# A transformer block stage with another attention value, another second norm and constant matmuls before the norms' spread

## The diff under test

The semaphores and tiles are renamed to fit. In the order of a block:

- ScalarE takes, per chunk, the key's two activations before the query's.
- The value becomes `ratio - ratio * 1/(1 + q * Ksum/eps)` with `ratio = KV/Ksum`: four operations on one column on VectorE, a logarithm that reads `q` with a scale and a bias of 1, and one VectorE pass per chunk instead of four (one for the denominator, three for the value).
- TensorE starts the centring of `h` for the first norm after the fourth query chunk, not the third. ScalarE does all four activations, then a table load, then the four squares.
- `gain` and `shift` of both norms move from ScalarE to VectorE.
- The second norm adds `out` to `h` on VectorE, takes the mean by one matmul with `c.mean`, and subtracts it on VectorE; the centring matmuls of `h` and `out` go. Variance matmuls of the first two chunks move into the feed-forward loop.
- `fill()` is a matmul of constants, 512 columns, into a bank that nobody reads: two before each wait for `rstd`, and two more around the last mean of the second norm.

```diff
@@ tensor
+                def fill():
+                    nc.tensor.matmul(bank[1][:], c.mean, c.square, start=True, stop=True)
                 def spread_rstd(m):
+                    fill()
+                    fill()
                     pe.wait_ge(rstd_done, m + 1)
...
-                    pe.wait_ge(q_made, 4 * i + 3)
+                    pe.wait_ge(q_made, 4 * i + 4)
                     for j in range(NCH):
...
-                    def centre_out(j):
-                        pe.wait_ge(out_done, 4 * i + j + 1)
-                        nc.tensor.matmul(p_cen[1][j][:], centre[:], out[j % 2][:], start=False, stop=True).then_inc(cen_done, 1)
+                    def mean_of(j):
+                        pe.wait_ge(added, 4 * i + j + 1)
+                        nc.tensor.matmul(p_mean[j][:], c.mean, h[:, ch(j)], start=True, stop=True).then_inc(mean_done, 1)
...
-                        if k == 2 and j:
-                            centre_out(j - 1)
-                        if k == 3:
-                            if j >= 2:
-                                pe.wait_ge(copied, 8 * i + 4 + j - 1)
-                            nc.tensor.matmul(p_cen[1][j][:], centre[:], h[:, ch(j)], start=True, stop=False)
-                    for j in range(NCH - 1):
-                        variance(2 * i + 1, j)
-                    centre_out(NCH - 1)
+                        if k == 3 and j:
+                            mean_of(j - 1)
+                        if k == 0 and j >= 2:
+                            variance(2 * i + 1, j - 2)
+                    variance(2 * i + 1, NCH - 2)
+                    fill()
+                    mean_of(NCH - 1)
+                    fill()
                     variance(2 * i + 1, NCH - 1)
                     spread_rstd(2 * i + 1)
@@ scalar
                 def inverse_root(m):
-                    nc.scalar.preload_act_table_set("natural_log_exp_and_others")
...
                     def logarithm(j):
-                        act.wait_ge(den_ready, 4 * i + j + 1)
-                        nc.scalar.activation(inv[:, ch(j)], low[:, ch(j)], ACT.Ln).then_inc(log_done, 1)
+                        nc.scalar.activation(inv[:, ch(j)], q[:, ch(j)], ACT.Ln, scale=ratio[:, 4:5],
+                                             bias=1.0).then_inc(log_done, 1)
...
-                    activate(0)
-                    activate(1)
-                    for j in range(2, NCH):
+                    for j in range(NCH):
                         activate(j)
-                        square(2 * i, j - 2)
-                    square(2 * i, NCH - 2)
-                    square(2 * i, NCH - 1)
+                    nc.scalar.preload_act_table_set("natural_log_exp_and_others")
+                    for j in range(NCH):
+                        square(2 * i, j)
                     inverse_root(2 * i)
                     nc.scalar.preload_act_table_set("gelu_apprx_tanh_and_others")
-                    gain_and_shift(2 * i, part(i, "ln1_s"), part(i, "ln1_b"))
...
                     finish(NCH - 1)
+                    nc.scalar.preload_act_table_set("natural_log_exp_and_others")
                     square(2 * i + 1, NCH - 2)
                     square(2 * i + 1, NCH - 1)
                     inverse_root(2 * i + 1)
-                    gain_and_shift(2 * i + 1, part(i, "ln2_s"), part(i, "ln2_b"))
@@ vector
+                def add_out(i, j):
+                    dve.wait_ge(out_done, 4 * i + j + 1)
+                    dve.wait_ge(hidden, 16 * i + FF * (j + 1))
+                    nc.vector.tensor_tensor(h[:, ch(j)], h[:, ch(j)], out[j % 2][:], ALU.add).then_inc(added, 1)
+                def less_mean(i, j):
+                    dve.wait_ge(mean_done, 4 * i + j + 1)
+                    nc.vector.tensor_tensor(h[:, ch(j)], h[:, ch(j)], p_mean[j][:], ALU.subtract).then_inc(centred, 1)
...
                         nc.vector.tensor_tensor(h[:, ch(j)], h[:, ch(j)], p_rstd[j][:], ALU.mult).then_inc(scaled, 1)
+                        dve.wait_ge(scaled, 4 * m + j + 1)
+                        nc.vector.tensor_scalar(h[:, ch(j)], h[:, ch(j)], gain, shift, ALU.mult, ALU.add).then_inc(shifted, 1)
...
+                    nc.vector.tensor_scalar(ratio[:, 4:5], total[:, 0:1], 1e6, None, ALU.mult).then_inc(over_eps, 1)
+                    nc.vector.tensor_scalar(ratio[:, 0:1], total[:, 0:1], 1e-30, None, ALU.max).then_inc(ratio_step, 1)
+                    nc.vector.reciprocal(ratio[:, 1:2], ratio[:, 0:1]).then_inc(ratio_step, 1)
+                    nc.vector.tensor_tensor(ratio[:, 2:3], total[:, 1:2], ratio[:, 1:2], ALU.mult).then_inc(ratio_step, 1)
+                    nc.vector.tensor_scalar(ratio[:, 3:4], ratio[:, 2:3], -1.0, None, ALU.mult).then_inc(ratio_made, 1)
...
+                        nc.vector.tensor_scalar(v[:, ch(j)], inv[:, ch(j)], ratio[:, 3:4], ratio[:, 2:3], ALU.mult,
+                                                ALU.add).then_inc(v_made, 1)
```

More of the change, by code:

```diff
@@ L1207, in stage_blocks @@
         sums, total = st.sb("sums", P, 2, NCH), st.sb("total", P, 2)
+        ratio = st.sb("ratio", P, 5)
         var, root, half, rstd = [st.sb(n, P, NT) for n in "var root half rstd".split()]
@@ L1211, in stage_blocks @@
         p_var = (bank[0], bank[7])
-        p_cen = (bank[4:8], [bank[5 + j % 2] for j in range(NCH)])
+        p_cen, p_mean = bank[4:8], [bank[5 + j % 2] for j in range(NCH)]
         p_rstd = bank[4:8]
@@ L1220, in part @@
                 at += cols
[L1222 to L1229, removed]
+        (w_even, w_odd, centre_made, signs, projected, k_low, q_low, k_exp, q_exp, k_one, q_one, k_used, q_made,
+         v_used, summed_up, over_eps, ratio_step, ratio_made, log_done, inverted, v_made, attended, activated, cen_done,
+         centred, added, mean_done, squared, var_done, var_read, rlog, rroot, newton, rstd_done, spread, scaled,
+         shifted, hidden, hid_made, summed, out_done) = [st.sem(n) for n in (
+             "w_even w_odd centre_made signs projected k_low q_low k_exp q_exp k_one q_one k_used q_made v_used "
+             "summed_up over_eps ratio_step ratio_made log_done inverted v_made attended activated cen_done centred added "
+             "mean_done squared var_done var_read rlog rroot newton rstd_done spread scaled shifted hidden "
+             "hid_made summed out_done").split()]
         w_in = (w_even, w_odd)
@@ L1285, in centre_attention @@
                         pe.wait_ge(activated, 4 * i + j + 1)
-                        nc.tensor.matmul(p_cen[0][j][:], centre[:], low[:, ch(j)], start=False, stop=True).then_inc(cen_done, 1)
-                    pe.wait_ge(q_made, 4 * i + 3)
+                        nc.tensor.matmul(p_cen[j][:], centre[:], low[:, ch(j)], start=False, stop=True).then_inc(cen_done, 1)
+                    pe.wait_ge(q_made, 4 * i + 4)
                     for j in range(NCH):
-                        nc.tensor.matmul(p_cen[0][j][:], centre[:], h[:, ch(j)], start=True, stop=False)
+                        nc.tensor.matmul(p_cen[j][:], centre[:], h[:, ch(j)], start=True, stop=False)
                     attend(0)
@@ L1339, in square @@
                 def square(m, j):
-                    act.wait_ge(copied, 4 * m + j + 1)
+                    act.wait_ge(centred, 4 * m + j + 1)
                     nc.scalar.activation(sq[:, ch(j)], h[:, ch(j)], ACT.Square).then_inc(squared, 1)
                 def inverse_root(m):
-                    nc.scalar.preload_act_table_set("natural_log_exp_and_others")
                     act.wait_ge(var_read, m + 1)
@@ L1348, in inverse_root @@
                     nc.scalar.activation(root[:], root[:], ACT.Exp, scale=-0.5).then_inc(rroot, 1)
[L1350 to L1353, removed]
                 nc.scalar.preload_act_table_set("natural_log_exp_and_others")
@@ L1364, in _ @@
                                              bias=minus[i % 2][:, 1:2]).then_inc(k_low, 1)
+                        act.wait_ge(k_low, 4 * i + j + 1)
+                        nc.scalar.activation(lowk[j % 2][:], lowk[j % 2][:], ACT.Exp, scale=-1.0).then_inc(k_exp, 1)
                         act.wait_ge(projected, 12 * i + 3 * j + 2)
@@ L1367, in _ @@
                                              bias=minus[i % 2][:, 0:1]).then_inc(q_low, 1)
-                        act.wait_ge(k_low, 4 * i + j + 1)
-                        nc.scalar.activation(lowk[j % 2][:], lowk[j % 2][:], ACT.Exp, scale=-1.0).then_inc(k_exp, 1)
                         act.wait_ge(q_low, 4 * i + j + 1)
@@ L1383, in activate @@
                         nc.scalar.activation(low[:, ch(j)], bank[j][:], ACT.Gelu_apprx_tanh, bias=part(i, "bo")).then_inc(activated, 1)
+                    act.wait_ge(over_eps, i + 1)
                     logarithm(0)
@@ L1404, in finish @@
                         if j >= 2:
-                            act.wait_ge(cen_done, 8 * i + 4 + j - 1)
+                            act.wait_ge(added, 4 * i + j - 1)
```

(32 more changed lines are left out.)

## The program it belongs to

```python
def _layernorm(x, scale, bias):                      # EPS_LN = 1e-06
    m = jnp.mean(x, axis=-1, keepdims=True)
    v = jnp.mean(jnp.square(x - m), axis=-1, keepdims=True)
    return (x - m) * jax.lax.rsqrt(v + EPS_LN) * scale + bias

def _block(x, p):                                    # EPS_Z = 1e-06
    residual = x
    q = jnp.einsum('nld,da->nla', x, Wq) + bq        # k and v alike
    ...
    Q = jax.nn.elu(q) + 1.0
    K = jax.nn.elu(k) + 1.0
    KV = jnp.einsum('nsh,nsh->nh', K, v)
    Ksum = jnp.sum(K, axis=1)
    Z = 1.0 / (Q * Ksum[:, None, :] + EPS_Z)
    V = Q * KV[:, None, :] * Z
    attn = jax.nn.gelu(jnp.einsum('nla,ad->nld', V, Wo) + bo)
    x = _layernorm(attn + residual, ln1_s, ln1_b)
    residual = x
    h = jax.nn.gelu(jnp.einsum('nld,df->nlf', x, Wf1) + bf1)      # F = 512
    ff = jax.nn.gelu(jnp.einsum('nlf,fd->nld', h, Wf2) + bf2)
    x = _layernorm(ff + residual, ln2_s, ln2_b)
    return (x, None)
```

## Baseline

| | before |
|---|---|
| median of three runs | 10004.74 us (10004.04 to 10012.23) |
| the profiled execution | 9996.79 us, span 9994.8 us |
| TensorE matmul busy, whole span | 8446.2 us (85%) |
| VectorE busy, whole span | 7766.9 us (78%) |
| ScalarE busy, whole span | 5840.0 us (58%) |
| the stage of blocks | 1246 to 1964 us of the span |
| in it: TensorE / VectorE / ScalarE busy | 630.88 / 265.66 / 372.27 of 718.00 us |
| in it: granted TensorE clock | 0.88 of full |

### Profiler output for the unedited kernel

The page is one execution under the profiler, slowest core; times in us unless marked ns, Lnnn a source line. Parts: engine busy times, 40 slices in busy tenths (PEclk is TensorE's granted clock), DMA queues, the critical chain, the costliest instruction groups (busy, mean ns, idle before and its releaser), DMA issues. The chain is left out here.

```text
span 9994.8 us, 146761 instructions
## 1 busy us (share of the span) xinstructions
PE 8446.2 (85%) x27550; PEld 4583.5 (46%) x27550; DVE 7766.9 (78%) x50195; ACT 5840.0 (58%) x36431; POOL 0.2 (0%) x4
## 2 busy tenths in 40 slices
PE   6879588825888888888888888888888888888887
PEld 5763445413444444444444444444444444444442
DVE  4543333367888888888888888888888888888884
ACT  2113155414667666667666667666666666666661
POOL 0000000000000000000000000000000000000000
PEclk8779688858999999999999999999999999999998
DMA  0000000000000000000000000000000000000000
GB/s 26 0 17 0 8 8 10 6 0 23 26 18 18 18 18 18 26 18 18 18 18 18 26 18 18 18 18 18 26 18 18 18 18 23 21 18 18 18 10 11
DMA packets 22070, 165.23 MB, mean 17 GB/s; under 512 B 5742, under 2 KB 10134, under 8 KB 12246
## 3 DMA queue, kind: packets, MB, share of 16 engines
q1 hardware_dynamic: 17803, 152.03, 3.9%
q10 hardware_dynamic: 3403, 4.59, 0.1%
HBM read 154.50 MB, written 2.11 MB: 16 GB/s over the span
## 5 line engine op out<-in xcount | busy, mean ns | idle before, releaser
L1867 PE MATMUL scan_carr<-top_constants 128*128 128x512 f32 x12288 | 5779.5, 606 | 0.0
L1867 PEld LDWEIGHTS scan_carr<-top_constants 128*128 128x128 f32 x12288 | 2179.1, 191 | 1959.6 <-issue 1959.6
L1863 PE MATMUL scan_carr<-scan_hist,top_constants 128*128 128x32 f32 x4096 | 836.8, 287 | 794.1 <-DVE scan_hist L2007 794.1
L1860 PEld LDWEIGHTS scan_carr<-top_constants 128*128 128x128 f32 x4096 | 778.4, 190 | 1048.7 <-issue 1048.7
L1863 PEld LDWEIGHTS scan_carr<-scan_hist,top_constants 128*128 128x128 f32 x4096 | 609.2, 188 | 1021.2 <-DVE scan_hist L2007 1021.2
L1908 ACT ACTIVATE scan_in_act<-scan_to_act 128x16 f32<-128x16 f32 x2048 | 344.1, 168 | 992.9 <-DVE scan_to_act L1976 992.9
L2007 DVE SCALAR_TENSOR_TENSOR scan_hist<-scan_rec,scan_ug 128x32 f32<-128x32 f32 x2048 | 393.5, 192 | 451.6 <-ACT scan_rec L1920 367.5
L1895 ACT ACTIVATE scan_to_dve<-scan_to_act 128x16 f32<-128x16 f32 x2048 | 344.1, 168 | 680.4 <-DVE scan_to_act L1961 680.4
L1860 PE MATMUL scan_carr<-top_constants 128*128 128x32 f32 x4096 | 623.6, 234 | 69.3 <-PEq L54 69.3
L1961 DVE TENSOR_TENSOR_SCAN scan_to_act<-scan_power 128x48 f32<-128x48 f32 x2048 | 546.1, 267 | 103.5
L1974 DVE TENSOR_TENSOR scan_pairs<-scan_to_dve,scan_units 128x32 f32<-128x32 f32 x4096 | 579.1, 183 | 0.0
(11 more groups left out here) (624 smaller groups left out, 13995.3 us busy)
## 6 DMA issues: line engine op xcount, KB each, us to landing
scan_rows<-recurrence_rows SPq DMA_DIRECT2D x64, 2048.0 KB, 7.0
l_packed<-in_L_attn SPq DMA_DIRECT2D x8, 774.5 KB, 4.2
top_constants<-in_constants SPq DMA_DIRECT2D x1, 2239.0 KB, 10.9
l0f_w<-in_L_ffn_W SPq DMA_DIRECT2D x1, 2048.0 KB
l0f_w<-in_L_ffn_W ACTq DMA_DIRECT2D x1, 2048.0 KB
mod_w<-in_L_wmod SPq DMA_DIRECT2D x4, 384.0 KB, 4.8
l0a_w_in<-in_L_attn_W_in SPq DMA_DIRECT2D x1, 1160.0 KB, 5.5
top_x<-in_x ACTq DMA_DIRECT2D x1, 1024.0 KB, 10.2
```

The lines of the kernel that those rows point to most:

```text
L1860: nc.tensor.matmul(carr[s % 2][:, 0:32], c.mean, c.eps32, start=True, stop=False)
L1863: nc.tensor.matmul(carr[s % 2][:, 0:32], c.mean, hist[b][:, r].rearrange("p c n -> p (c n)"), start=False, stop=True).then_inc(carrier, 1)
L1867: nc.tensor.matmul(carr[(s + 1) % 2][:], c.mean, c.square, start=True, stop=True)
```

## On the chip

About level: a run takes 0.23% less time than it did.

| | before | after |
|---|---|---|
| median of nine runs | 10004.74 us (9996.69 to 10012.87) | 9981.1 us (9970.15 to 9990.46) |
| ratio, 95% interval | | 0.9977 (0.9967 to 0.9987) |
| profiled execution | 9996.79 us, span 9994.8 us | 9990.35 us, span 9988.6 us |
| stage of blocks, first projection to last multiply | 1249.0 to 1963.0 us: 714.0 us | 1264.1 to 1957.7 us: 693.7 us |

The kernel is 23.6 us faster, 0.23%. The two profiled spans differ by 6.2 us only, mostly because the stage began 15.1 us later after the change, behind layers that the change does not touch. Runs of one kernel lie 16 to 20 us apart, so the parts are read inside the stage. There the change is worth 714.0 - 693.7 = 20.3 us, 2.5 us per block.

What follows compares the result with a forecast made beforehand. Eight blocks run one after another in about 718 us of 9994.8 us, their feed-forward part bound by TensorE. Gains of 1.3 + 1.6 + 2 + 0.2 = 5.1 us per block, 41 us over eight, give 9964 us, range 9922 to 9996.

Steps and rivals of the forecast that it cites:

- Attention: From the sum of the keys on: attention values stop holding TensorE, 1 to 2 us per block back, say 1.3.
- Feed-forward and tail: TensorE-bound feed-forward: 3.5 us less centring, about 1.9 us of variance matmuls moved in, longer tail; net about 1.6 us.
- The two norms: Both norms' spreads run at low clock; constant matmuls hold the clock only in part, saving 1 us per norm.
- ScalarE freed of gain and shift: In the norms, ScalarE no longer does gain and shift, which gives 0.2 us per block.
- The way to slower: Constant matmuls in norms and tail at low clock: 6 to 7 us lost per block, about 10020 us.

## Review

### Why the prediction was right in sign and too large in size

The main cause of the outcome: the change made the last attention value ready 6.5 us earlier in each of the eight blocks, and none of it reached the time, as attention took 18.73 us after 18.75. TensorE's order of attend and centre matmuls gave back 3.6 us of it, up to 1 us of this perhaps by a lower clock; the other 2.9 us lie in the two parts that stand behind a table load of ScalarE. The gain of 2.64 us per block (88.81 to 86.17 us) came from elsewhere: 1.65 us from fewer TensorE passes in the feed-forward loop, 0.22 us in the projection, where ScalarE no longer has gain and shift ahead of it, and in these traces 0.77 us from the constant matmuls and the clock: 1.97 us saved in the second norm, less 1.21 us lost in the tail and the first norm.

The forecast was 5.1 us per block, 41 us in all, 9964 us; measured were 9981.1 us, 23.6 us faster than 10004.74 and inside the stated range of 9922 to 9996. The forecast gave 0.77 to a gain of over 0.2%; the gain is 0.23%, with an interval of 0.13 to 0.33%, which leaves open on which side of 0.2% it lies.

- **Attention, forecast 1.3 us, measured 0.02 us.** This is the step that failed. It said that the values would stop holding TensorE, and that the gelu table load, the alternating attend and centre matmuls and the table load before the squares would leave 1 to 2 us. It named the three obstacles and priced them too low; they left nothing. The last value came 5.60 instead of 12.09 us after the sum of the keys. Then the fourth activation came 6.23 us after it instead of 1.90, because the third attend matmul stood in TensorE's list behind a centre matmul that waited for an activation; the squares waited for a table load (3.50 us instead of 2.57); and the variance matmuls, ahead of which TensorE now waits 0.82 us for the squares, ran in part at low clock (a granted clock of 0.62 to 0.96 by block, 0.95 to 1.00 before), so that this part took 3.40 us instead of 2.18. With the four attend matmuls put ahead of the four centre matmuls, and nothing else changed, the whole stretch took 15.13 us and the kernel 9948.86 us, at a ratio of 0.9951 to the kernel before. With the new value alone in the old kernel the stretch took 17.58 us, and the time could not be told from the old one (ratio 0.9996, 0.9987 to 1.0005). So with ScalarE's old order most of it was lost as well.
- **Feed-forward and tail, forecast 1.6 us, measured 0.55 us.** The loop gained what was counted: from the end of the first norm's spread to the last output activation a block took 31.01 us after 32.66, with TensorE busy without a gap in both. This is the whole 1.6 us of the forecast, 3.5 - 1.9; the longer tail that it names behind the loop has no price in that sum. It lost 1.10 us (8.16 to 9.26 us): its constant matmul and mean ran at low clock, at about 2 us in place of 1. Without any constant matmul the tail took 8.08 us.
- **The two norms, forecast 1 us saved in each, measured 1.97 us saved in the second and 0.11 us lost in the first.** That the sum comes near 2 us is luck. From `rstd` to the end of its spread the second norm took 4.06 us instead of 6.03, as the clock was fully back: the spread took 3.73 us, against the 3.4 us that the forecast worked out for full clock. The first took 6.46 us instead of 6.35: its two constants ran at low clock, 3.76 us in the block shown, and held the spread back by 2.05 us in the mean, which is more than the spread then saved (4.40 us instead of 6.29). With the two constants around the last mean taken out, the second norm did the same: its spread started 2.1 us after `rstd` and ended 6.45 us after it, although two constants still stood ahead of its wait.
- **ScalarE freed of gain and shift, forecast 0.2 us, measured 0.22 us.** From the end of the second norm's spread to the sum of the keys a block took 14.05 us instead of 14.27. ScalarE's first activation comes 0.52 us earlier, 0.96 us behind the spread instead of 1.48. But with the key's two activations first, the first query chunk reaches VectorE 2.6 us after that activation instead of 2.3, and VectorE takes it in its fixed place. Gain and shift were not moved by themselves, so the two effects are told apart by the trace alone. Behind the first norm the same 0.58 us brought nothing, as TensorE had work without a gap.
- **The way to slower** was that constants at low clock cost more than they bring, 6 to 7 us per block. They did run at low clock. They earned about 2.2 us in the second norm and cost 1.18 us in the tail and 0.43 us in the first norm. Without all of them a block is only 0.61 us longer and the kernel takes 9989.96 us, at a ratio of 0.9991 (0.9982 to 1.0), whose interval overlaps the changed kernel's. Neither the whole-run times nor the traces, whose blocks differ by over 3 us within one run, settle whether they are worth having.

The Trainium skill says in "PSUM — Partial Sum Buffer", section "Engine vs sequencer instructions", that matmuls start and complete in program order. This trace agrees: the third attend matmul, whose value was ready at 1370.43 us at the latest, started at 1372.86 us, right behind the centre matmul of 1371.89 us.

What stays open: how the 2.9 us of the values' time that even the turned order does not keep divide between the two table loads, and why the clock returns where it does. Without any constants the first norm's spread ended 6.03 us after `rstd`, 0.43 us sooner than with them, but between 5.40 and 6.75 us from block to block of one run.

### What to carry to other kernels

When a result comes earlier, look first at what the next engine has queued between the result's first and second use: an in-order list that alternates the new work with work that waits for another engine gives the time back, and turning the list cost nothing here. Price work that is added to hold a clock at the low clock, where it runs, and put it so far ahead of the work it serves that the clock is back by then; compare with the kernel without it, since most of what it earned here it also cost. Cut the parts of a block where the engine that limits them begins and ends, or a wait that costs nothing is taken for a gain. Read a small stage inside a long kernel from its own window, as untouched layers moved its start by 15 us between two profiles.

### What the runs showed of the hardware that was not expected

A change of ScalarE's table between activations cost one load and no more. Ahead of the gelu, the exponentials ended at 1368.71 + 1.13 = 1369.84 us, the load began at 1369.86 us and took 1.28 us, and the first gelu began at 1371.15 us. The Trainium skill, in "ScalarE: Activation LUTs", section "What ACT_TABLE_LOAD costs", gives about 1283 ns for the load, with which this trace agrees, and a drain of about 1380 ns beside it, which this trace does not show; here the measurement decides.

The granted clock was 0.54 and 0.60 in the tail and the second norm before the change and 0.72 and 1.00 after it. The windows, first before:

```profile
1594.20:1600.40 6.20, 3.41 (x12) 2.04 (x11) 1.39 (x5) 2.34 (x4) 0.00 (x0) 0.54 0.00 0
1600.40:1606.10 5.70, 5.65 (x31) 5.65 (x32) 1.92 (x3) 1.62 (x2) 0.00 (x0) 0.60 0.00 0
```

and after:

```profile
1424.40:1430.40 6.00, 5.43 (x14) 2.68 (x14) 0.69 (x1) 0.62 (x2) 0.00 (x0) 0.72 0.00 0
1433.10:1436.70 3.60, 3.60 (x33) 3.52 (x32) 2.35 (x5) 0.00 (x0) 0.00 (x0) 1.00 0.00 0
```

In the second window before, TensorE was busy 5.65 of 5.70 us with the spread's matmuls and yet had 0.60 of the clock: the busy time of a stretch did not tell its clock. Ahead of it the engine had waited, at 3.41 busy of 6.20 us; after the change it had been busy 5.43 of 6.00 us.
